# The second time mix runs in two rooms between the convolution's tiles, the first is ordered tile by tile

### What does this kernel compute?

```python
def _bi_wkv(r, k, v, w, u, time_emb):
    tf = sigmoid(sum(time_emb, -1))
    decay = exp(-exp(w)) * (0.5 + 0.5 * tf)
    ek = exp(min(k, 30)); ekv = ek * v
    nf, df = forward scans  a = a * decay + (ekv, ek)
    nb, db = the same backwards
    euk = exp(min(u + k, 30))
    num = nf + nb - ekv + euk * v
    den = df + db - ek + euk
    return sigmoid(r) * (num / max(den, 1e-8)) * (0.8 + 0.2 * tf)

def _L0_attn_ref(x, in_proj_w, conv_w, dt_bias, A_log, D, norm_w, out_proj_w):
    zxbcdt = x @ in_proj_w.T                  # 512 -> 1024 z, 1280 xBC, 64 dt
    xBC = _causal_conv1d_silu(xBC, conv_w)    # 4 taps
    dt = softplus(dt + dt_bias)
    y = _ssd_chunk_scan(xh, dt, A, B, C, D, 64)
    y = y * silu(z); y = y * rsqrt(mean(y * y) + 1e-05) * norm_w
    return y @ out_proj_w.T

x = x + _L0_attn_ref(_L0_cond_ref(x, fside, fside, w, u, cond), ...)
x = x + _L0_ffn_ref(_L0_cond2_ref(x, fside, fside, w2, u2, cond), w1, w2)
x = x + _L1_attn_ref(_L1_cond_ref(x, fside, fside, ...), Wq, Wk, Wv, Wo)
x = x + _L1_ffn_ref(_L1_cond2_ref(x, fside, fside, ...), W, ln_w, ln_b)
```

### What was edited?

It orders instructions anew and adds or removes none. ScalarE: the first mix's inverse trails its exponentials by 2 tiles instead of 4, the sigmoid gates with their two table loads stand behind two tiles of exponentials instead of four, and steps of the second mix come before the last inverses. GpSimd: the two products of the second mix's first tile go ahead of the first mix's last sums, and the memset of `xeo` goes to the start. VectorE: the first mix's clamps run one tile ahead of the scans instead of two; of the second mix two clamps and the scans of tile 0 come ahead of the convolution, and the rest goes between its ten tiles, two steps a tile. The second mix's lags let its two slots overlap.

```diff
         @block.scalar
         def _(act):
-            first = cond.scalar(act, (0, CT))
+            first, second = cond.scalar(act, (0, 2)), after.scalar(act, (0, 1))
             setup_scalar(nc, act, k, bank[6][:, 0:1])
             some(first, 1)
             setup_logs(nc, act, k)
-            some(first, 2 * CT - 1)
+            some(first, 3)
 
             nc.scalar.preload_act_table_set("sigmoid_and_others")
             cond.gate_scalar(act)
             nc.scalar.preload_act_table_set(EXP_LN)
+            some(first, 8)
+            some(second, 2)
+            some(first, 2)
+            some(second, 2)
             whole(first)
-            second = after.scalar(act)
-            some(second, 12)
...
                 conv_in(i)
                 if i == 0:
                     dt_exp()
+                if i == 1:
+                    some(second, 2)
                 if i == 2:
                     dt_log()
+                    some(second, 2)
                 if i == 4:
                     dt_decays()
+                if i == 5:
+                    some(second, 4)
+                if i == 7:
                     some(second, 2)
             whole(second)
...
         @block.gpsimd
         def _(pool):
             nc.gpsimd.memset(btok[:, :, :, :], 0.0).then_inc(pool_init, 1)
-            whole(cond.gpsimd(pool, (0, 1)))
-
-            second = after.gpsimd(pool)
-            some(second, 12)
             nc.gpsimd.memset(xeo[:, :, :, :, :], 0.0).then_inc(pool_init, 1)
+            first, second = cond.gpsimd(pool, (0, 1)), after.gpsimd(pool, (0, 1))
+            some(first, 17)
+            some(second, 2)
+            whole(first)
             whole(second)
...
-            first = cond.vector(v, (0, 2, 3))
+            first, second = cond.vector(v, (0, 1, 2)), after.vector(v, (0, 1, 1))
             some(first, 1)
             setup_vector(nc, v, k)
+            some(first, 17)
+            some(second, 1)
+            some(first, 5)
+            some(second, 1)
             whole(first)
-            second = after.vector(v)
-            some(second, 18)
+            some(second, 4)
...
                     cumulated()
                 if i == 4:
                     decays()
-                    some(second, 3)
-                if i == 6:
-                    some(second, 2)
+                some(second, 2 if i < 8 else 1)
             whole(second)
             taps.close()
```

### Where does the old version spend its time?

One profiled execution on the slowest core, in us unless ns is written; L12 is line 12 of the kernel. 1 busy time (PEld: TensorE's weight loads), 2 busy tenths in 40 slices (PEclk: granted clock), 3 DMA queues, 4 the chain that ended last, 5 costly groups with the idle time before them and its releaser, 6 DMA issues. The chain is left out here.

```text
span 588.4 us, 7223 instructions; the slowest of 8 cores (576.0 to 588.4 us)
## 1 busy us (share of the span) xinstructions
PE 439.5 (75%) x2630; PEld 254.6 (43%) x2630; DVE 391.0 (66%) x653; ACT 243.4 (41%) x422; POOL 215.7 (37%) x205
## 2 busy tenths in 40 slices
PE   0095077799988797799423745779998899999977
PEld 0032033345455465434121223334686566666656
DVE  5886688923687786666969599540627965657643
ACT  4512242431044546646455792721113333443431
POOL 4685411500844375481643322020405732233300
PEclk9999579788865555578856777789998989999999
DMA  7980003000093000160075000039333100000001
GB/s 209 316 209 0 0 1 41 1 0 0 2 282 131 19 2 3 56 232 0 0 229 198 0 2 1 2 105 333 65 72 75 69 1 0 2 2 1 1 1 36
DMA packets 11943, 39.66 MB, mean 67 GB/s; under 512 B 4164, under 2 KB 6596, under 8 KB 10244
## 3 DMA queue, kind: packets, MB, share of 16 engines
q1 hardware_dynamic: 11620, 33.96, 19.4%
q10 hardware_dynamic: 288, 5.24, 2.6%
HBM read 35.33 MB, written 0.72 MB: 61 GB/s over the span
## 5 line engine op out<-in xcount | busy, mean ns | idle before, releaser
L568 PE MATMUL m_bank<-cin,big 128*128 128x512 f32 (+1 forms) x136 | 71.2, 680 | 54.6 <-ACT work L808 24.1
L568 PEld LDWEIGHTS m_bank<-cin,big 128*128 128x128 f32 (+1 forms) x136 | 27.9, 214 | 95.0 <-issue 60.1
L1874 POOL TENSOR_SCALAR work<-work,a_total 128x128 f32<-128x128 f32 (+1 forms) x64 | 35.9, 561 | 70.1 <-DVE a_total L1927 69.9
L1838 ACT ACTIVATE work<-a_bank,a_nmax 128x128 f32<-128x128 f32 (+1 forms) x64 | 33.8, 528 | 64.4 <-DVE a_nmax L1922 64.2
L1922 DVE TENSOR_REDUCE a_nmax<-a_bank 128x1 f32<-128x128 f32 (+1 forms) x64 | 31.0, 486 | 30.2 <-PE a_bank L1734 29.3
L1733 PE MATMUL a_bank<-a_keys,a_q 128*128 128x128 f32 (+3 forms) x128 | 48.1, 462 | 2.7 <-ACT work L1838 2.7
L220 DVE TENSOR_TENSOR_SCAN work<-dve_bank,work 128x512 f32<-128x512 f32 x32 | 37.8, 1208 | 8.2 <-POOL work L165 8.2
L220 DVE TENSOR_TENSOR_SCAN work<-dve_bank,edges,work 128x512 f32<-128x512 f32 x32 | 39.7, 1272 | 0.6
L1776 PE MATMUL a_bank<-a_q,big 128*128 128x256 f32 x128 | 33.9, 392 | 2.0 <-ACT a_q L1826 2.0
L1112 DVE TENSOR_TENSOR m_late<-m_late,dve_bank 128x512 f32<-128x512 f32 x32 | 21.6, 674 | 18.3 <-ACT m_late L874 18.3
L149 ACT ACTIVATE work<-work 128x512 f32<-128x512 f32 x16 | 10.0, 627 | 55.9 <-POOL work L176 55.9
(11 more groups left out here) (300 smaller groups left out, 1022.8 us busy)
## 6 DMA issues: line engine op xcount, KB each, us to landing
big<-in_w1T SPq DMA_DIRECT2D x1, 4096.0 KB, 21.1
work<-in_w2T SPq DMA_DIRECT2D x2, 2048.0 KB, 9.2
wq<-in_wq SPq DMA_DIRECT2D x1, 4096.0 KB, 19.8
big<-in_wo ACTq DMA_DIRECT2D x1, 4096.0 KB, 22.7
big<-in_winT SPq DMA_DIRECT2D x1, 2688.0 KB, 17.7
big<-in_winT SPq DMA_DIRECT2D x1, 2048.0 KB, 20.3
m_wout<-in_woutT SPq DMA_DIRECT2D x1, 2048.0 KB
m_y<-in_fT SPq DMA_DIRECT2D x4, 256.0 KB, 5.2
```

What stands on the lines that cost most here:

```text
L568: mm = nc.tensor.matmul(out[0:width, :], win[:, i, first:first + width], cin[:, i, :], start=(i == 0), stop=(i == CT - 1))
L1838: nc.scalar.activation(probs[:, n % NP_, 0:w], bank[n % 3][:, 0:w], ACT.Exp, bias=nmax[:, n % 8:n % 8 + 1], accum_out=total[:, n % 8:n % 8 ...
L1874: nc.gpsimd.tensor_scalar(probs[:, n % NP_, 0:w], probs[:, n % NP_, 0:w], total[:, n % 8:n % 8 + 1], 1.0, ALU.mult, ALU.mult).then_inc(poo ...
```

### What were the times without the change?

| what | value |
|---|---|
| time, median of 3 | 587.55 us (587.33 to 591.7) |
| profiled execution | 590.22 us, span 588.4 us on its slowest core |
| cores | 576.0 to 588.4 us, mean granted clock 0.819 to 0.849 |
| PE busy | 439.5 us, 75% |
| DVE busy | 391.0 us, 66% |
| ACT busy | 243.4 us, 41% |
| POOL busy | 215.7 us, 37% |

### Did it help?

New time over old: 0.9848, so faster.

The changed kernel takes 578.4 us, the kernel before beside it 588.53 us: a ratio of 0.9848, 95% interval 0.9817 to 0.9879. On a second chip, it took 576.25 us against 582.41: 0.9885, interval 0.9842 to 0.9928. So it is faster by 1.2 to 1.5%, 6 to 10 us, about half of the 18.5 us that were forecast, and outside the forecast range. Some executions are slowed on one die by a lower granted clock: ratios leave them out (so they are not the quotients of the two times beside them), and as the profiled execution of before is one (median clock 0.825 on cores 0 to 3, 0.846 on cores 4 to 7), its stages behind the convolution are compared on cores 4 to 7.

What follows compares the result with a forecast made beforehand. VectorE was taken to set the pace to about 118 us, with TensorE's sixth z projection gating what follows. 587.5 us, less 20 for its earlier read-out, plus 1.5 for a lower clock, gave 569 us, range 564.5 to 576.

Steps and rivals of the forecast that it cites:

- What bounds the stage: From 0 to about 118 us: VectorE sets the pace, waiting 2.04 and 1.61 us per second-mix tile ahead of the convolution.
- Main cause of the gain: Ahead of and in the convolution: taps and dt chain fill VectorE's waits, removing 11.0, about 2.1 and about 1.6, together 14.7 us.
- The first mix: First mix: no 3.58 us GpSimd wait for sigmoids, one clamp pair less before the scans; VectorE ends near 41.3, not 44.5.
- no inversion: New instruction orders: none holds VectorE for more than a microsecond; ScalarE reaches each inverse and exponential before its user.
- From the convolution to the next stage: TensorE's sixth z projection gates what follows; its read-out moves from 128.7 to near 109 us, 20 us earlier.
- The sum: Whole kernel: 587.5 - 20 + 1.5, so 569 us; the program after the sixth z projection shifts as a whole.
- 1.5 us for a lower granted clock: TensorE: its shorter gaps are still gaps, so a lower clock may give 1 to 3 us back; 1.5 in the sum.

### Why was the prediction right in its direction and twice too large?

**What bounds the stage (right).** The forecast said that VectorE sets the pace of the first 118 us, and that ahead of the convolution it waits in each tile of the second mix, 2.04 us for a GpSimd product and 1.61 us for a ScalarE inverse. With convolution taps put into these waits, VectorE is busy 30.2 of 32 us between 48 and 80 us, where it was busy 21.2.

**Main cause of the gain (right; that the size matches is in part luck).** From the end of the first mix to the end of the convolution VectorE took 74.2 us before (44.5 to 118.6) and 59.1 us after (50.0 to 109.0): 15.1 us less, against 14.7 forecast. With only the second mix's places changed and the first mix left as it was, the convolution ended at 106.9 to 107.7 us instead of 117.6 to 118.9, and the kernel took 575.76 us against 582.72, a ratio of 0.9879, like the whole change (0.9848 and 0.9885 on two chips). The filled waits are the gain. But with the second mix's places alone changed the stretch took 63.0 us, 11.2 less than before. The other 3.9 us come with the two clamp pairs, four exponentials and two products that the change runs inside the first mix, where they have to be paid for.

**The first mix (wrong, 8.7 us; the main cause of the shortfall).** The forecast had the first mix end at 41.3 us, 3 us earlier; it ended at 50.0, 5.5 us later. The step that failed is the price of the clamps: the forecast's sum has no term for a clamp that takes longer in its new place. With GpSimd idle a clamp takes 0.43 or 0.48 us. The new order puts most of them beside GpSimd's products and sums, and there they took up to 1.49 us, and the 128x2 edge products 0.98 to 1.31 us instead of 0.23. Written so that their second operand comes from PSUM, the same clamps took 0.66 to 0.74 us wherever they stood. In the changed kernel's order the first mix then ended at 43.0 to 44.2 us instead of 49.2 to 51.6, the convolution at 103.1 to 104.3 instead of 108.3 to 110.6, and the kernel took 568.96 us against 582.72, a ratio of 0.9757. About 3 us of that time were won in the third mix, further on, whose clamps got the new form too. A clue stood in the trace of before, and the forecast passed over it (timeline of VectorE, kernel before):

```profile
11.40 1.49 DVE L210 TENSOR_SCALAR m_y<-m_y,u 128x512 f32<-128x512 f32 x1
...
18.26 1.48 DVE L210 TENSOR_SCALAR m_y<-m_y,u 128x512 f32<-128x512 f32 x1
...
44.70 0.48 DVE L210 TENSOR_SCALAR work<-m_y,u 128x512 f32<-128x512 f32 x1
```

The first two run beside GpSimd instructions that began at 11.19 and 18.01 us, the third with GpSimd idle.

The Trainium skill, page "SBUF — State Buffer", section "Who interferes with whom", has VectorE and GpSimd share a pair of ports that tensor_scalar can take in a 2-port mode and then holds, or waits for, a whole instruction long. The trace agrees: an edge product ended 0.02 us after the GpSimd instruction beside it, two clamps 0.28 and 0.29 us after theirs. The ends of GpSimd's instructions are rough in a profile, so it doesn't show whether such a clamp does nothing at all until then. The same section says that an instruction with at most one SBUF input outside these modes does not contend; the clamps with a PSUM operand, 734 to 743 ns throughout for the one that adds u, agree.

The rest, about 2 of the 8.7 us, is the order itself. With the clamps in the PSUM form the first mix still ended near 43.5 us: its last inverse on ScalarE stands behind exponentials of the second mix that wait for a clamp, and VectorE waited 2.59 us for it in both forms. The forecast that no inversion (a step placed ahead of one that is needed sooner) holds VectorE for more than a microsecond was wrong there. With the clamps, exponentials and products of the second mix moved behind the first mix, the first mix ended at 41.6 to 45.0 us and the convolution about 3 us earlier than in the change (104.5 to 108.0 against 108.3 to 110.6 us). The last finish still waited 2.64 us, now for GpSimd's last gate product as before the change. In the whole time, 575.37 us against 582.72 of before, that can't be told apart from the change. And the new order of the first mix alone, forecast at 3 us, gave about 1 us in the stage and a ratio of 0.9976, whose interval (0.9937 to 1.0015) holds no change.

**From the convolution to the next stage (its baseline wrong, about 5 us).** The forecast put the read-out of the sixth z projection 8 us behind VectorE's end; it came 9.1 us behind (118.15 and 109.02). What it misread was before: it took 128.7 us from a core that ran at a low granted clock, where TensorE needed 22.15 us for its last 40 matmuls of the projections. On core 7, at a higher clock, they took 17.72 us and the read-out stood at 124.56, 4.1 us earlier. On the cores with the higher clock the next stage began at 124.4 to 125.4 us in the kernel before, 7 us behind VectorE's end, and at 117.8 to 119.0 after, nearly 10 us behind. So of 9.4 us won at the end of the convolution 3 were given back there. In the kernel before, TensorE ran these last five projections without a pause, and ScalarE began the ten silus nearly 4 us before VectorE's last taps ended; after the change the silus begin 1.5 us before that end, and TensorE waits 4.44 us for the read-out behind them and then takes 5.31 us for a projection that takes 3.6 to 3.7 us at full clock. The windows of the changed kernel on core 7 show the idle stretch and the clock behind it (PE busy first, PEclk third from the end):

```profile
108.40:112.80 4.40, 0.00 (x0) 0.00 (x0) 0.62 (x1) 4.40 (x10) 4.40 (x7) 0.98 0.00 0
112.80:115.50 2.70, 2.70 (x3) 1.18 (x4) 0.00 (x0) 1.41 (x3) 0.11 (x1) 0.50 0.00 0
115.50:118.10 2.60, 2.60 (x8) 1.20 (x7) 0.00 (x0) 0.00 (x0) 0.00 (x0) 0.89 0.00 0
```

With two read-outs moved ahead of the silus, the sixth projection followed the fifth without that wait and the next stage began 4.4 us earlier. The whole time, 574.64 us against 576.25 of the changed kernel on that chip, didn't follow in full, and why is open.

**The sum.** Forecast: 18 at the end of the convolution, 20 at the next stage, 18.5 at the end. Measured: 9.4 at the end of the convolution and 6.5 at the next stage, on cores 4 to 7; in the time 6.2 us on one chip and 10.1 on the other, where the kernel before itself differed by 6.1 us. The forecast's 1.5 us for a lower granted clock are there, in the sixth projection (5.31 instead of 3.6 to 3.7 us), and the 6.5 have them taken off already. From VectorE's first copy of the chunk states, 15 to 18 us into the next stage, to its end each core needed 436 to 441 us before and 432 to 442 us after, so the rest of the program neither won nor lost by more than its spread.

### What carries over to other kernels?

When work is moved into the idle time of one engine, price each instruction by rows in which its new neighbours run, not by its fastest row; a group whose minimum and maximum differ by three times (479 and 1,494 ns for a clamp in the kernel before) is a sign that its price may depend on the neighbour. On VectorE, look for tensor_scalar beside GpSimd work, and try the form with an operand in PSUM: it is slower alone (0.66 to 0.74 us against 0.43 to 0.48) and faster in company (up to 1.49 us before). Take the baseline of a stage from all cores, not from the slowest alone: here its low clock held 4 us of a gain that wasn't there (a read-out at 128.70 us on core 3 and at 124.56 on core 7).

### What did the runs show of the hardware?

- A 128x2 tensor_scalar on VectorE took 1.31 us where it takes 0.23, and ended with GpSimd's instruction: the price looks like the rest of the neighbour's run, and not like a share of bandwidth, for so small an instruction was hit as hard as a clamp of 128x512.
- In the kernel before, a clamp that began at 11.06 us, 0.13 us ahead of a GpSimd product, took 0.42 us, and the product 1.41 instead of 1.26; the next clamp, begun inside that product, took 1.49.
- A scalar_tensor_tensor with one SBUF and one PSUM operand kept 734 to 743 ns beside GpSimd. With both inputs in SBUF (L247) it took 0.75 us alone and 0.80 to 1.78 us beside a product or sum of GpSimd.
- TensorE's projection of eight matmuls took 3.6 us at full clock and 5.31 us directly after 4.44 us of idling, with a granted clock of 0.50 (1.2 GHz) in its first 2.7 us.
